# A feed-forward stage whose side products are dealt out one behind each product, with statistics moved by one unit and a new order of the last products

## The diff under test

Nothing is computed differently. In units 2 to 5 each product is followed by one use of a shared bank: the two halves of `hadamard`, `turn_plain` and `turn_mixed` are dealt out one by one, and the Hadamard mixing moves from the end of the unit before into the unit itself. Units 1, 6 and 7 hold it behind products "5" and "4" of the gate. The layer-norm statistics of the second pair (`stats.read`, `stats.finish`) move on VectorE from unit 0 into unit 1. In unit 0 the order of products, transposes and mixing changes on all engines. The last unit's down products are made in eight banks, with all tokens of one k tile before those of the other. The load of the down weights goes behind the block loads. The lists of ScalarE, VectorE and GpSimd follow. The diff is cut; the comments that name an engine are added.

```diff
+        LAST_BANKS = [down_bank[0], down_bank[1], bank_for(RUNS - 1, 1, "6"), bank_for(RUNS - 1, 1, "7"),
+                      bank_for(RUNS - 1, 1, "2"), bank_for(RUNS - 1, 1, "5"), down_bank[0], down_bank[1]]
...
-                if NG <= s + 1 < RUNS:
-                    load_down(s + 1)
                 if s == NG - 1:
                     for name in ORDER[3:]:
                         load_block(name)
+                if NG <= s + 1 < RUNS:
+                    load_down(s + 1)
...
-            mix_tokens(0)
-            mix_tokens(1)
             add_up(1, 0)
-            mix_tokens(2)
+            for n in range(TB):
+                mix_tokens(n)
+            pieces_lo(1, 0)
             w2_lo(1)
-            mix_tokens(3)
-            pieces_lo(1, 0)
...
# ScalarE
             gate(0, 0)
             middle(0, 0)
             gate(0, 1)
-            middle(0, 1)
             had_hi(0, 0)
             had_hi(0, 1)
             first_turned(0)
-            w2_hi(1)
+            middle(0, 1)
             gate(0, 2)
             first_turned(1)
+            gate(0, 3)
+            first_turned(2)
+            piece(1, 0, 0)
+            piece(1, 0, 1)
             middle(0, 2)
-            first_turned(2)
-            gate(0, 3)
             first_turned(3)
-            for n in range(4):
-                piece(1, 0, n)
+            piece(1, 0, 2)
+            piece(1, 0, 3)
             middle(0, 3)
-            had_hi(1, 0)
-            had_hi(1, 1)
             for s in range(1, RUNS):
                 j = turns(s)
                 copy(s, 0)
+                if s == 1:
+                    w2_hi(1)
+                if j is not None:
+                    had_hi(s, 0)
                 piece(s, 1, 0)
+                if j is not None:
+                    had_hi(s, 1)
                 piece(s, 1, 1)
...
+                if j is not None:
+                    later_turned(j, 0, 0)
                 gate(s, 1)
+                if j is None and s < NG:
+                    had_hi(s, 0)
                 piece(s, 1, 3)
+                if j is not None:
+                    later_turned(j, 0, 1)
+                if j is None and s < NG:
+                    had_hi(s, 1)
+                gate(s, 2)
+                gate(s, 3)
                 if s + 1 < NG:
                     w2_hi(s + 1)
-                gate(s, 2)
-                if j is not None:
-                    later_turned(j, 0)
-                gate(s, 3)
...
# VectorE
                 x_tile = x_res[:, pair_rows(s) + n, :]
-                dve.tensor_tensor(x_tile, down_bank[n % 2][:, :], x_tile, ALU.add).then_inc(added, 1)
+                bank = LAST_BANKS[n] if s == RUNS - 1 else down_bank[n % 2]
+                dve.tensor_tensor(x_tile, bank[:, :], x_tile, ALU.add).then_inc(added, 1)
...
             norm(0)
             mul(0, 0)
-            norm(1)
             low(0, 0)
-            dve.wait_ge(leaving.added, leaving.added_count)
-            stats.read(dve, 3)
-            stats.finish(dve, 2, 2)
-            mul(0, 1)
-            norm(2)
-            low(0, 1)
             had_lo(0, 0)
             had_lo(0, 1)
+            norm(1)
+            mul(0, 1)
             first_turned(0)
+            low(0, 1)
+            norm(2)
+            first_turned(1)
             norm(3)
-            first_turned(1)
+            first_turned(2)
             mul(0, 2)
             low(0, 2)
-            first_turned(2)
             first_turned(3)
             mul(0, 3)
             low(0, 3)
-            had_lo(1, 0)
-            had_lo(1, 1)
             for s in range(1, RUNS):
                 j = turns(s)
+                if j is not None:
+                    had_lo(s, 0)
                 sum_up(s, 0, "6")
+                if j is not None:
+                    had_lo(s, 1)
                 sum_up(s, 0, "2")
                 if j is not None:
                     norm(TB + j)
+                if s == 1:
+                    dve.wait_ge(leaving.added, leaving.added_count)
+                    stats.read(dve, 3)
                 add(s - 1, 0)
                 sum_up(s, 0, "7")
+                if s <= NG - 1:
+                    add(s - 1, 1)
                 sum_up(s, 0, "5")
                 sum_up(s, 0, "5'")
-                add(s - 1, 1)
+                if j is not None:
+                    later_turned(j, 0, 0)
+                elif s < NG:
+                    had_lo(s, 0)
+                else:
+                    add(s - 1, 1)
                 sum_up(s, 0, "4")
                 if j is not None:
-                    later_turned(j, 0)
+                    later_turned(j, 0, 1)
+                elif s < NG:
+                    had_lo(s, 1)
                 sum_up(s, 0, "3")
                 add(s - 1, 2)
                 add(s - 1, 3)
+                if s == 1:
+                    stats.finish(dve, 2, 2)
                 sum_up(s, 1, "6")
                 add(s - 1, 4)
                 sum_up(s, 1, "2")
...
                 if j is not None:
-                    later_turned(j, 1)
+                    later_turned(j, 1, 0)
                 low(s, 2)
                 sum_up(s, 1, "3")
                 mul(s, 3)
+                if j is not None:
+                    later_turned(j, 1, 1)
                 low(s, 3)
-                if s + 1 < NG:
-                    had_lo(s + 1, 0)
-                    had_lo(s + 1, 1)
...
# TensorE
+            def last_down(b, k, tiles):
+
+                for t in tiles:
+                    n = TB * b + t
+                    bank, ts = LAST_BANKS[n][:, :], slice(t * P, (t + 1) * P)
+                    first = k == b
+                    if first and n in (0, 1, 6, 7):
+                        pe.wait_ge(*bank_free[n % 2])
+                        if n < 2:
+                            bank_free[n] = (added, 2 * TB * (RUNS - 1) + n + 1)
+                    elif first:
+                        name = {2: "6", 3: "7", 4: "2", 5: "5"}[n]
+                        pe.wait_ge(*freed(RUNS - 1, ORDER.index(name), 1))
+                    for j, (w, x) in enumerate(((mid_hi, down_hi), (mid_hi, down_lo), (mid_lo, down_hi))):
+                        ins = pe.matmul(bank, w[:, k, b, ts], x[:, (RUNS - 1) % 2, k, :], start=first and j == 0,
+                                        stop=not first and j == 2)
+                    if not first:
+                        ins.then_inc(down_done, 1)
+
+            def hadamard(g, k):
+                if k == 0:
+                    pe.wait_ge(w2_ready, g + 1)
+                pe.wait_ge(*bank_free[k])
+                pe.matmul(down_bank[k][:, :], had[:, :], w2T_hi[:, k, :], start=True, stop=False)
+                pe.matmul(down_bank[k][:, :], had[:, :], w2T_lo[:, k, :], start=False, stop=True).then_inc(had_done, 1)
+                bank_free[k] = (down_ready, KG * g + k + 1)
+
...
             dense(0, 1)
             leaving.last_output(pe)
             dense(1, 0)
+            pe.wait_ge(entry.had_ready, 1)
+            hadamard(0, 0)
+            hadamard(0, 1)
             dense(1, 1)
-            pe.wait_ge(entry.had_ready, 1)
-            hadamard(0)
-            turn_mixed(0, 0)
+            turn_mixed(0, 0, 0)
+            turn_mixed(0, 0, 1)
             dense(2, 0)
-            turn_mixed(1, 2)
+            turn_mixed(1, 2, 0)
+            turn_mixed(1, 2, 1)
+            dense(3, 0)
+            turn_mixed(2, 4, 0)
+            turn_mixed(2, 4, 1)
             dense(2, 1)
-            turn_mixed(2, 4)
-            dense(3, 0)
-            turn_mixed(3, 6)
+            turn_mixed(3, 6, 0)
+            turn_mixed(3, 6, 1)
             dense(3, 1)
-            hadamard(1)
             for s in range(1, RUNS):
                 j = turns(s)
                 product(s, 0, "1")
+                if j is not None:
+                    hadamard(s, 0)
                 product(s, 0, "6")
+                if j is not None:
+                    hadamard(s, 1)
                 product(s, 0, "2")
                 down(s - 1, 0)
                 product(s, 0, "7")
+                if s < NG:
+                    down(s - 1, 1)
                 product(s, 0, "5")
-                down(s - 1, 1)
+                if j is not None:
+                    turn_plain(j, 0)
+                elif s < NG:
+                    hadamard(s, 0)
+                else:
+                    down(s - 1, 1)
                 product(s, 0, "4")
                 if j is not None:
-                    turn_plain(j)
+                    turn_plain(j, 1)
+                elif s < NG:
+                    hadamard(s, 1)
                 product(s, 0, "3")
                 down(s - 1, 2)
                 product(s, 1, "1")
@@ -2592,12 +2647,20 @@
                 down(s - 1, 7)
                 product(s, 1, "4")
                 if j is not None:
-                    turn_mixed(TB + j, turn_count(j, 1))
+                    turn_mixed(TB + j, turn_count(j, 1), 0)
+                elif s == RUNS - 1:
```

(59 more changed lines are left out.)

## What the kernel has to compute

```python
def _L1_ffn_ref(x, W1, W2, W3):          # D = 512, H = 2048
    up_gate = jnp.einsum('bsd,hd->bsh', x, W1)
    up_lin = jnp.einsum('bsd,hd->bsh', x, W3)
    hidden = jax.nn.silu(up_gate) * up_lin
    hidden = fwht(hidden)
    return jnp.einsum('bsh,dh->bsd', hidden, W2)
...
x = x + _L1_ffn_ref(_layernorm(x, axis=-1), L1_ffn_W1, L1_ffn_W2, L1_ffn_W3)
```

## The kernel as it stood

| | |
|---|---|
| median of three runs | 2099.11 us (2096.6 to 2099.14) |
| profiled execution | 2096.97 us |
| its span | 2095.3 us |
| busy, share of the span | TensorE 94%, VectorE 71%, GpSimd 52%, ScalarE 45% |
| mean granted TensorE clock | 0.984 |

### Profiler output for the unedited kernel

The page is one execution under the profiler, slowest core; times in us unless marked ns, Lnnn a source line. Parts: engine busy times, 40 slices in busy tenths (PEclk is TensorE's granted clock), DMA queues, the critical chain, the costliest instruction groups (busy, mean ns, idle before and its releaser), DMA issues.

```text
span 2095.3 us, 29422 instructions
## 1 busy us (share of the span) xinstructions
PE 1969.8 (94%) x9673; PEld 1628.4 (78%) x9677; DVE 1480.7 (71%) x2321; ACT 940.5 (45%) x1822; POOL 1082.1 (52%) x1038
## 2 busy tenths in 40 slices
PE   4989999967999999999999999999969999999998
PEld 4766888856878888887888888888858777878887
DVE  7985698877786676768676666666675766667666
ACT  4543299954444454544444444444433433333231
POOL 1100044444866676766666566666645655454451
PEclk9999999988999999999999999999989999999999
DMA  7350299974656656566555555555513334343211
GB/s 288 126 192 26 88 361 410 409 259 146 206 171 168 191 159 200 171 172 191 153 166 167 154 145 155 161 161 160 172 51 101 116 121 134 113 160 111 71 61 61
DMA packets 157292, 347.15 MB, mean 166 GB/s; under 512 B 16897, under 2 KB 32641, under 8 KB 157185
## 3 DMA queue, kind: packets, MB, share of 16 engines
q1 hardware_dynamic: 137120, 279.20, 42.4%
q0 software_dynamic: 20064, 66.60, 9.5%
HBM read 234.85 MB, written 110.89 MB: 165 GB/s over the span
## 4 chain that ended last, share of the span: by engine, by line
PE 65%; DVE 7%; issue 2%; ACT 2%; POOL 1%; DMA 1%; SPq 0%; DVEq 0%; POOLq 0%; ACTq 0%
PE t_score L53 22%; PE f_up L53 13%; PE t_out L53 8%; PE f_down L53 8%; PE t_o L53 7%; PE t_q L53 7%; DVE x_res L1708 1%; DVE t_sums L1726 1%; DMA entry_xT_lo<-ffn_blocks 1%; DVE f_up L2385 1%; DVE f_up L2374 0%; DVE t_v_lo L1695 0%; DVE t_ln_xn L216 0%; DVE x_res L1809 0%; DVE x_res L1798 0%
## 5 line engine op out<-in xcount | busy, mean ns | idle before, releaser
L1500 POOL TENSOR_TENSOR t_pT_lo<-t_pT_raw,t_pT_hi 128x512 fp32r<-128x512 f32 x256 | 327.6, 1299 | 214.1 <-ACT t_pT_hi L1616 212.4
L1726 DVE TENSOR_REDUCE t_sums<-t_score 128x1 f32<-128x512 f32 x256 | 169.5, 687 | 128.8 <-PE t_score L53 128.4
L1631 ACT ACTIVATE t_probs<-t_score,t_sums 128x512 f32<-128x512 f32 x256 | 174.9, 683 | 84.1 <-DVE t_sums L1726 68.7
L1716 DVE STREAM_TRANSPOSE t_blocks<-t_probs 128x512 f32<-128x512 f32 x256 | 172.6, 693 | 24.0 <-ACT t_probs L1631 24.0
L1708 DVE SCALAR_TENSOR_TENSOR x_res<-t_out,t_sums,x_res 128x512 f32<-128x512 f32 x256 | 179.1, 741 | 9.4 <-PE t_out L53 9.4
L1616 ACT ACTIVATE t_pT_hi<-t_pT_raw 128x512 fp32r<-128x512 f32 x256 | 159.8, 625 | 3.9 <-DMA t_pT_raw<-turned_blocks 3.7
L2155 POOL TENSOR_TENSOR entry_w_lo<-ffn_raw,entry_w_hi 128x512 fp32r<-128x512 f32 (+1 forms) x60 | 61.3, 1021 | 159.5 <-ACT entry_w_hi L2207 158.7
L2260 ACT ACTIVATE f_mid_hi<-f_up 128x512 fp32r<-128x512 f32 x64 | 38.3, 598 | 233.8 <-DVE f_up L2385 233.8
L1610 ACT ACTIVATE t_o_hi<-t_o 128x512 fp32r<-128x512 f32 x64 | 38.3, 598 | 218.8 <-PE t_o L53 218.8
L2396 DVE TENSOR_TENSOR x_res<-f_down,x_res 128x512 f32<-128x512 f32 x128 | 87.9, 686 | 67.0 <-PE f_down L53 67.0
L1596 ACT ACTIVATE t_k_hi<-t_score 128x512 fp32r<-128x512 f32 x64 | 38.3, 598 | 202.8 <-PE t_score L53 202.8
(11 more groups left out here) (352 smaller groups left out, 6310.7 us busy)
## 6 DMA issues: line engine op xcount, KB each, us to landing
turned_blocks<-t_blocks SPq DMA_DIRECT2D x256, 256.0 KB, 3.6
t_pT_raw<-turned_blocks SPq DMA_DIRECT2D x256, 256.0 KB, 4.1
e_up_raw<-in_L_ffn_Wrt_up_dram SPq DMA_DIRECT2D x47, 512.0 KB, 10.7
e_down_raw<-in_L_ffn_Wrt_down_dram SPq DMA_DIRECT2D x47, 512.0 KB, 10.1
ffn_raw<-in_L_ffn_W_dram SPq DMA_DIRECT2D x32, 512.0 KB, 4.0
outputs_by_expert<-e_y_out POOLq DMA_DIRECT2D x47, 256.0 KB, 5.9
wq_raw<-in_L_xattn_Wq_dram POOLq DMA_DIRECT2D x32, 256.0 KB, 4.4
wk_raw<-in_L_xattn_Wk_dram POOLq DMA_DIRECT2D x32, 256.0 KB, 2.9
```

Of the source, the lines that this page charges most:

```text
L1500: pool.tensor_tensor(pT_lo[:, q], pT_raw[:, q], f32(pT_hi[:, q]), ALU.subtract).then_inc(p_ready, 1)
L1631: act.activation(probs[:, t % 2, :], score_bank[t][:, :], ACT.Exp, bias=neg_max[:, t:t + 1], accum_out=inv[:, p, t:t + 1]).then_inc(exp_re ...
L1716: dve.transpose(blocks[:, :, :, t, :].rearrange("p a t j -> p t a j"), probs[:, t % 2, :].rearrange("p (t a j) -> p t a j", a=Q4, j=BLK)). ...
L1726: dve.tensor_reduce(neg_max[:, t:t + 1], score_bank[t][:, :], AX.X, ALU.max, negate=True).then_inc(max_ready, 1)
```

## Timing with the edit

Faster: a run takes 1.5% less time than it did.

The changed kernel takes 2067.01 us (2066.55 to 2068.31, median of four), the kernel before, run beside it, 2097.93 us (2096.6 to 2099.14). The ratio is 0.9849, with a 95% interval of 0.9838 to 0.9861: 31 us faster.

The account below looks back on a forecast made before the run. TensorE was taken to bound the feed-forward stage, stopping where a shared bank is still being read out. Gains of 11 - 2 + 10 + 5 + 3.5 + 0.5 = 28 us gave 2071 us, range 2060 to 2085.

Parts of the forecast that it names:

- The step that failed: Unit 0: the 9.87 us stop waits behind the second pair's statistics on VectorE; about 12 us gained, less about 1 us.
- The price of the statistics in unit 1: Unit 1: the moved statistics take VectorE about 7 us between sums, with thin slack; charged 2 us.
- The folded units: Units 2 to 5, waits of 8.3 and 3.1 us, counted with 2.2 us in units 6 and 7; 10 us gained.
- The waits: Units 2 to 7: dealing the bank uses out removes most of 13.6 us of waits, say 10 us.
- The clock term: Around such stops the granted clock dips to 0.91, costing 1.8 us; four dips make some 6 us, 5 counted.
- The end: At the end the 2.5 us stop and the slow matmuls behind it go: 3.5 us gained.
- the block loads: The block loads give 0.5 us.
- The rival, that VectorE would fall behind,: VectorE falls behind in its fixed order; units 1 to 7 each gain some 5 us of waits: 2106 us; slower 0.03.

## Looking back

### Why the prediction was right in the sum and wrong about unit 0

**The main cause.** The kernel is 31 us faster (2067.01 us after 2097.93) since TensorE rarely stops any more for two shared PSUM banks that other engines have not yet read out, and its clock no longer falls behind such stops. In the traces of the feed-forward stage its stops fell from 27.4 to 5.2 us; 23.5 of the 27.4 stood in front of uses of these banks. An estimate from the granted clock, summed over the time in which TensorE was busy, puts the slow matmuls at 11 us before and at nothing after. 15.07 us come from units 2 to 5, the folded ones, which also transpose the second pair's inputs (148.63 to 133.56 us), 12.60 us from unit 0 (44.81 to 32.21 us, 0.9 of them a product that moved into unit 1), 3.46 us from the end, 4.38 us from units 6 to 8, and unit 1 pays 2.05 us. That is 33.46 us of the traced stage; the two traced executions entered it 3.06 us apart (1547.1 and 1550.16 us) behind unchanged code.

**The sum was right.** 2071 us was forecast, with 2060 to 2085 as the range, 28 us below the kernel before. It was summed from the idle times in front of the uses of the shared banks, plus the slow matmuls behind them. That this is where the time went is borne out, but one term came out for the wrong reason, and two were too small.

**The step that failed: why unit 0 stopped.** The 9.87 us stop in front of unit 0's first transposes was put down to the second pair's layer-norm statistics on VectorE, which stood ahead of the Hadamard low part (the read-out that frees the bank). They are the smaller part. With the statistics moved alone, the kernel before gained 2.5 us (ratio 0.9989, interval 0.9979 to 0.9998), its unit 0 became 3.30 us shorter, and it still stopped there for 5.87 us, for the low part then waited behind a norm that needs GpSimd's mixing. In the changed kernel with the statistics put back, unit 0 grew by 4.93 us to 37.14 us, still 7.67 us less than before. Moving the low parts alone ahead of the statistics turned 9.87 us into 1.05 us and brought 5.57 us one use later; moving both left 1.05, 0.94 and 2.99 us at the first three uses. The stop belonged to the whole of VectorE's list, and each thing taken out of it handed much of the stop to the next. The forecast of about 12 us for this unit, 11 us without the product that moves out of it, met the measured 12.60 and 11.7 us by luck: the change reorders all the lists, and 7.6 us of the gain came only with the new order of products, mixing and norms. Which of those moves matters most stays open.

**The price of the statistics in unit 1** was put at 2 us, for their time on VectorE between the sums. It is 2.36 us in the changed kernel: unit 1 takes 36.58 us with them and 34.22 us without. 1.6 us of it are one stop, at a down product whose bank is read out behind the statistics' chain of small steps. In the kernel before, moving them cost unit 1 only 0.50 us (34.53 to 35.03 us).

**The folded units.** 10 us of waits and 5 us of clock were counted for units 2 to 7; they gained 17.58 us. The waits were sized well: 13.6 us became 3.3 us, 10.3 us less. The clock term was too small: by the granted clock the slow matmuls of these units cost 6.8 us before, and nothing after. The sum held the error, for a stretch at 0.91 that costs 1.8 us, four times, is 7.2 us and not some 6, of which 5 were counted. One line was also misread, without an effect on the sum: of the two waits of 1.1 us put down to units 6 and 7, one stood at the start of unit 2, and there the changed kernel waits 2.3 us. Why the units stopped was read rightly: a use of a shared bank came before the last one had been read out. Two parts of the change act here, and the forecast did not see that neither gives much without the other. With the Hadamard products put back at the unit's end the kernel took 2078.78 us, and they waited 0.86 and 1.97 us in a unit. With the transposes paired again it took 2076.97 us, with stops of 0.87, 0.62 and 1.35 us in a unit. Each gives back over 11 us of 15. What pays is the spacing of all uses: with one product of 1.36 us (six matmuls, one every 0.23 us) behind each use, ScalarE and VectorE have read a bank out before it is wanted, to within 0.3 us, and a pair back to back makes VectorE late for the uses that follow.

**The clock.** In the kernel before, stretches behind such stops show a granted clock of 0.91. In the changed kernel every 20 us stretch from 1560 to 2060 us shows 1.00. The slow matmuls went with the stops, as was forecast. In unit 0 they were put at 2.5 us, and by the granted clock they cost 2.7 us.

**The end and the block loads.** The end was put at 3.5 us and measured 3.46 us. Part of that is the traced execution's own: in three other runs that keep the old end it took 42.70 to 42.75 us, not 43.56, at a full clock, which leaves 2.6 us. The loads of the second pair were put at 0.5 us; unit 8, which they feed, is 1.87 us shorter. The stops shown there before were 0.8 and 0.6 us; the rest was not taken apart. No run undid the new end or the new order of the loads alone, so that these two gains are theirs is argued from the stops that went, and not shown.

**The rival, that VectorE would fall behind,** did not come about: its work is the same 1481 us, and besides three waits of 0.3 us TensorE stops for it only twice, for 1.6 us in unit 1 and for 2.3 us at the start of unit 2.

### What to carry to other kernels

Where a few buffers are shared by many small uses, count the distance between two uses of the same buffer in work that needs none of them, and compare it with the whole read-out, including what stands ahead of it in the readers' lists; space all the uses, since here two pairs left back to back in a unit gave back 11.3 us of 15. A releaser named beside a long stop is only the last obstacle: before pricing its removal, ask what in that engine's list would hold the same instruction up next. Cut the trace into units at a repeated instruction and compare lengths, for a difference of 2 us in a unit is plain where the whole time scatters by several.

### What the runs showed of the hardware

Small VectorE steps took longer beside GpSimd. With the statistics in unit 0, where GpSimd stands idle at that time, one step of their chain takes 0.17 us; in unit 1 of the changed kernel the same step takes 1.22 us while GpSimd subtracts. First the statistics put back, then the changed kernel:

```profile
1566.58 0.17 DVE L126 TENSOR_TENSOR rstd_work<-rstd_work,mean_var 128x8 f32<-128x8 f32 x1
```

```profile
1602.49 1.29 POOL L2158 TENSOR_TENSOR entry_w_lo<-ffn_raw,entry_w_hi 128x512 fp32r<-128x512 f32 x1
...
1602.59 1.22 DVE L126 TENSOR_TENSOR rstd_work<-rstd_work,mean_var 128x8 f32<-128x8 f32 x1
```

The chain as a whole takes 3.1 us in the first and 6.4 us in the second. Likewise one of a norm's two steps, which mostly takes 0.54 us, took 2.59 us beside a GpSimd subtraction of 2.35 us, and ended 0.29 us behind it; that was in the kernel before with the low parts first and the statistics moved. The Trainium skill says in "SBUF — State Buffer", section "SBUF: two separate sides", that VectorE and GpSimd share a pair of ports under an exclusive lock, which the one that starts first holds for its whole instruction, and that this concerns VectorE steps with two inputs in SBUF or in a two-port mode. The rows of the small step agree with it: it has two inputs in SBUF, started 0.10 us after the subtraction and ended 0.03 us after it. That this is what lengthened it, or the norm, was not tried apart.

A stop does not always bring a slower clock. With the transposes paired, TensorE stopped for 2.33 us at the start of unit 2, and the granted clock from 1624 to 1628 us was 0.57, mostly the lower of its two levels (1.2 GHz, where 1.00 is 2.4 GHz). In the changed kernel it stopped for 2.32 us at the same place, and the clock stayed at 1.00. Both stretches start 1 us after the first matmul behind the stop.

```profile
1624.00:1628.00 4.00, 4.00 (x12) 3.10 (x11) 3.75 (x6) 1.67 (x3) 3.92 (x5) 0.57 0.83 331
```

```profile
1621.90:1625.90 4.00, 4.00 (x19) 3.31 (x18) 4.00 (x7) 1.68 (x3) 3.92 (x5) 1.00 0.84 338
```

The first line is of the run with the transposes paired, the second of the changed kernel: 12 matmuls fall into 4 us, not 19. In units 3 and 4 of the run with the transposes paired the clock stayed at 1.00 too, with stops of 0.87, 0.62 and 1.35 us in a unit. Even one execution shows both: in the kernel before with the low parts first, TensorE stopped for 2.06 us at the end of unit 2 and again at the end of unit 3, and only the first stop brought a slower clock.

```profile
1658.00:1668.00 10.00, 7.94 (x28) 5.87 (x27) 6.83 (x11) 4.46 (x10) 3.64 (x6) 0.83 0.54 141
1696.00:1706.00 10.00, 7.94 (x35) 6.41 (x35) 7.87 (x13) 5.04 (x11) 4.22 (x6) 1.00 0.59 171
```
